# Extra bf16 matmuls on TensorE in the wave loop and in the last backtrack steps of an alignment kernel

### What is the reference?

```python
def _align_one(small, large):
    D = _pairwise_euclidean(small, large)
    R = _dtw_cost(D)             # R[i,j] = D[i,j] + min(up, left, diagonal)
    i_idx, j_idx, valid = _backtrack(R, T_small, T_large)
    contrib = small[i_idx] * valid[:, None]
    return jnp.zeros((T_large, d)).at[j_idx].add(contrib)
...
x = x + tanh(g_xattn[0]) * _L0_xattn_ref(ctx_1024, layernorm(x))
x = x + tanh(g_ffn[0]) * _L0_ffn_ref(layernorm(x), ...)
x = x + tanh(g_xattn[1]) * _L1_xattn_ref(layernorm(x), ctx_1024, ctx_1024, mask, ...)
x = x + tanh(g_ffn[1]) * _L1_ffn_ref(layernorm(x), ...)
```

### Which lines change?

`warm` gets a width. Every `wave` on TensorE with t above 14 ends with spare matmuls of 384 columns into bank 0: one for odd t, two for even t. Each of the last 11 backtrack steps gets, behind its spare matmul of 384 columns, one of 192.

```diff
-            def warm(n, bank):
+            def warm(n, bank, w=384):
 
                 for i in range(n):
-                    pe.matmul(PS[:, bank, 0:384], weigh[:, 0, :], weigh[:].rearrange("p i d -> p (i d)"), start=True, stop=True)
+                    pe.matmul(PS[:, bank, 0:w], weigh[:, 0, :], weigh[:].rearrange("p i d -> p (i d)")[:, 0:w], start=True, stop=True)
...
                 if t % 2 and t >= 5:
                     weighed((t - 5) // 2)
+                if t > 14:
+                    warm(2 - t % 2, 0, 384)
...
                 if i >= NV - 3 - 11:
                     warm(1, 7)
+                    warm(1, 7, 192)
             warm(4, 7)
```

### What did one profiled run look like?

The page is one execution under the profiler, slowest core; times in us unless marked ns, Lnnn a source line. Parts: engine busy times, 40 slices in busy tenths (PEclk is TensorE's granted clock), DMA queues, the critical chain, the costliest instruction groups (busy, mean ns, idle before and its releaser), DMA issues.

```text
span 500.4 us, 7488 instructions
## 1 busy us (share of the span) xinstructions
PE 411.3 (82%) x2651; PEld 268.5 (54%) x2651; DVE 321.0 (64%) x863; ACT 212.3 (42%) x382; POOL 92.6 (19%) x163
## 2 busy tenths in 40 slices
PE   1999673888888778379998999954997589999995
PEld 0344232455555346234975777723876356676764
DVE  4553384889888699965652329488896365845543
ACT  2586363676677311105605434421577424222220
POOL 3700021333333122210010000002666000000000
PEclk9999795555555555555998999975799999999998
DMA  7999788933320133310076000000000000000001
GB/s 246 377 365 295 193 199 169 246 127 131 131 99 0 54 130 129 132 52 0 3 218 239 0 1 0 1 1 1 1 3 1 4 1 0 1 1 2 0 1 37
DMA packets 28057, 44.92 MB, mean 90 GB/s; under 512 B 3183, under 2 KB 25312, under 8 KB 27632
## 3 DMA queue, kind: packets, MB, share of 16 engines
q1 hardware_dynamic: 28016, 44.40, 28.4%
HBM read 38.52 MB, written 5.88 MB: 89 GB/s over the span
## 4 chain that ended last, share of the span: by engine, by line
PE 54%; DVE 17%; DMA 10%; ACT 10%; issue 6%; SPq 1%; DVEq 0%; POOL 0%; ACTq 0%
PE PS L679 11%; DMA dist<-CA 6%; PE PS L689 5%; DVE mrow L1177 5%; PE PS L651 5%; PE PS L857 4%; PE PS L859 4%; PE PS L544 3%; DMA R<-dist 3%; PE PS L807 3%; DVE mrow L1181 3%; PE PS L557 3%; PE PS L559 3%; ACT CA L1040 2%; PE PS L560 2%
## 5 line engine op out<-in xcount | busy, mean ns | idle before, releaser
L544 PEld LDWEIGHTS PS<-R,cst 128*128 128x128 f32 x138 | 37.6, 310 | 42.1 <-issue 39.4
L1243 DVE SCALAR_TENSOR_TENSOR X<-PS,sm,X 128x128 f32<-128x128 f32 x128 | 36.0, 344 | 36.5 <-PE PS L679 36.2
L458 POOL TENSOR_TENSOR diff<-R 128x188 f32<-128x188 f32 x70 | 34.8, 497 | 106.3 <-DVE PS L1141 106.3
L1148 DVE TENSOR_TENSOR_SCAN R<-PS,R 128x188 f32<-128x188 f32 x70 | 42.3, 604 | 16.9 <-ACT R L900 13.2
L544 PE MATMUL PS<-R,cst 128*128 128x1 f32 x138 | 33.3, 310 | 21.6 <-ACT R L900 19.9
L475 POOL TENSOR_TENSOR CA<-CA,mrun 112x2000 f32<-112x2000 f32 x8 | 28.2, 3529 | 98.9 <-DVE mrun L1329 98.9
L1075 ACT ACTIVATE CA<-PS 128x448 f32<-128x448 f32 x32 | 17.4, 543 | 54.8 <-PE PS L859 51.6
L1127 DVE TENSOR_SCALAR CA<-PS,st 128x376 f32<-128x376 f32 x32 | 19.4, 608 | 26.2 <-PE PS L535 23.0
L679 PEld LDWEIGHTS PS<-CA 128*128 128x128 f32 x256 | 31.9, 197 | 7.8 <-issue 4.8
L1381 DVE TENSOR_TENSOR CA<-CA,PS 128x448 f32<-128x448 f32 x32 | 19.7, 620 | 23.6 <-ACT CA L1075 10.9
L528 PE MATMUL PS<-CA,cst 128*64 128x376 f32 x128 | 29.4, 542 | 6.3 <-ACT CA L887 5.6
(11 more groups left out here) (192 smaller groups left out, 809.0 us busy)
## 6 DMA issues: line engine op xcount, KB each, us to landing
VM<-in_ctxT SPq DMA_DIRECT2D x9, 752.0 KB, 10.9
CA<-in_ctx SPq DMA_DIRECT2D x1, 6000.0 KB
R<-in_ctx SPq DMA_DIRECT2D x1, 6000.0 KB
dist<-CA SPq DMA_DIRECT2D x32, 165.4 KB
R<-dist SPq DMA_DIRECT2D x6, 661.5 KB, 9.8
VM<-in_ctxT SPq DMA_DIRECT2D x4, 744.0 KB, 11.1
CA<-in_ctxT SPq DMA_DIRECT2D x3, 752.0 KB, 11.6
CA<-in_w SPq DMA_DIRECT2D x2, 1024.0 KB, 8.2
```

Of the source, the lines that this page charges most:

```text
L458: pool.tensor_tensor(slot(diff[:, (t - 1) // 2 % 3], t - 1), Rv[:, t - 1, 1:SW], Rv[:, t - 1, 0:BR], ALU.subtract).then_inc(v_g, 1)
L544: pe.matmul(PS[:, 7, t:t + 1], C("shift"), Rv[:, t, BR:BR + 1], start=True, stop=True).then_inc(w_shift, 1)
L1148: dve.tensor_tensor_scan(Rv[:, t, 1:SW], slot(best, t), Rv[:, t, 1:SW], Rv[:, t, 0:1], ALU.min, ALU.add).then_inc(w_row, 1)
L1243: ins = dve.scalar_tensor_tensor(X[:, 4 * th + t, :], PS[:, 6 + th, 128 * t:128 * t + 128], cf[:, 4 * th + t, e:e + 1], X[:, 4 * th + t, : ...
```

### What were the times without the change?

| | |
|---|---|
| time, median of 3 runs | 502.7 us (498.64 to 504.88) |
| the profiled execution | 502.19 us, span 500.4 us |
| mean granted TensorE clock | 0.793 of full speed |
| busy share: PE, DVE, ACT, POOL | 82%, 64%, 42%, 19% |
| granted clock, slices 8 to 18 (about 88 to 225 us) | 0.5 |
| granted clock from about 239 us on | 1.0, but for 331 to 358 us and about 399 to 402 us |

### What did the forecast say?

VectorE was taken to pace the waves, TensorE alone the chain behind the backtrack. Saving 4 us in 20 pairs, losing 6 in 9 and saving 5 behind was called net 3 to 5 us less: 498 us, range 487 to 514.

### Did it help?

The edit cost 1.1% of the run time.

The kernel after the change took 505.84 us (median of 26 runs, 500.69 to 510.29), the kernel before 499.57 us on the same occasions (26 runs, 494.54 to 504.88). The ratio is 1.0108 with a 95% interval of 1.0079 to 1.0137: about 1.1% slower, within 2%. The ratios in this document compare fast runs alone and so can differ a little from the quotient of the two medians beside them (here 1.0126). The profiled executions took 502.19 us before and 508.28 us after, each some 2.5 us above its median; the profiled span grew from 500.4 to 506.5 us, by 6.1 us.

A forecast was written before the change was run, and what follows sets the result against it.

The forecast's parts named there:

- that this queue would bring up the clock: Waves and the chain behind the backtrack: the fuller TensorE queue raises the granted clock in part of the waves, and earlier behind.
- 20 of 29 pairs at full clock: Waves: 20 pairs of steps run at full TensorE clock and save 0.2 us each, 4 us in all.
- the price of a clock that stays down: Waves: at clock 0.5 each pair gets 0.97 us more TensorE work and grows by about 0.7 us.
- the way to the slower side: Waves: clock stays at one half, TensorE bounds 29 pairs, 20 us more, 522 us; slower by over 2% had chance 0.19.
- the free time of TensorE in a pair: Waves: TensorE, busy 4.47 of 5.00 us at half clock, has about 0.28 us free in a pair.
- nine pairs at half clock: Waves: 9 pairs stay at half clock and cost 0.7 us each, 6 us in all.
- The doubt that the clock would hold: Waves: full clock doesn't hold throughout, since at twice the speed the same work leaves TensorE half idle.
- What full clock is worth in the waves: Waves: at full clock TensorE's work fits and can at best return VectorE's wait of 0.2 us per pair.
- That the second short spare matmul fits into a backtrack step: Last 11 backtrack steps: the second spare matmul costs about 0.16 us and fits into 0.24 us of idle time.
- a gathering of the path at full clock: Chain behind the backtrack: 12.2 us and the spare matmuls between would halve, up to 7 us saved, 5 counted.

### Why was the prediction wrong?

The forecast was 3 to 5 us less, 498 us from 502.7, by a higher TensorE clock in most of the waves and behind the backtrack. Measured were 6.3 us more, 505.84 against 499.57 us (ratio 1.0108, 1.0079 to 1.0137). The number 505.84 us lies inside the stated range of 487 to 514 us, but the direction was wrong. The sum behind the forecast gives 4 - 6 + 5 = 3 us less, the lower end of what it was said to give, and it started from a median of three runs that lay 3 us above that of 26.

**The main cause.** The wave steps come in pairs: VectorE scans twice, and TensorE hands a column on for each scan and does its other work between. In them the granted clock stayed at 0.5, and at that clock the spare matmuls, whose results nobody reads, make TensorE's in-order queue the bound: by the starts of its matmuls it needs 1.93 us in a pair without the spare ones and 2.89 us with them, and the pair took 2.63 us before. The 0.26 to 0.27 us on top in 26 pairs are 7.0 of the 7.4 us by which the last scan comes later (163.33 and 170.77 us); the other 0.4 us were there before the first spare matmul. With only the waves' spare matmuls the kernel took 507.61 us, ratio 1.0159 (1.0073 to 1.0245); with only the second spare matmul of the last backtrack steps 498.53 us, 0.998 (0.9939 to 1.002). With the waves' spare matmuls cut from 384 to 256 columns the queue needs 2.57 us by the same sum, the pair took 2.62 us, and the kernel 499.21 us, 0.9982 (0.9934 to 1.003).

**The step that failed: that this queue would bring up the clock.** The forecast counted 20 of 29 pairs at full clock; there were none. The clock was at 0.50 from 75 us until 172.7 us, behind the last scan. The change's queue ran from 93.2 to 171 us without a wait, and the clock stayed at 0.5 all the same. Why this queue is not enough stays open. The mechanism itself is real. With three spare matmuls in every wave step, six instead of three in a pair, the clock rose at about 100.5 us and stayed up: the pair fell to 2.34 us, and the kernel took 492.35 us against 498.98, ratio 0.9881 (0.9804 to 0.9959). With four it rose at about 94.7 us, and a single run took 495.1 us. So the same measure at half the amount was not a smaller gain but a loss: below the rise, what goes beyond TensorE's free time is paid in full. The Trainium skill says in "TensorE: Matmul & The Clock Gate", section "What's actually happening", that "the default state is throttled, and activity releases the throttle". The two fuller queues agree; the change's queue, 2.89 us of work in a pair of 2.89 us, ran at 0.50 for 78 us and did not release it, so a queue without a wait was by itself not enough here.

**The step that was mis-sized: the price of a clock that stays down.** As the way to the slower side the prediction named just this, TensorE as the bound of the waves, and gave it 0.7 us in a pair, 20 us in all, 522 us. The measured price is 0.26 to 0.27 us in a pair and 7.0 us. The mis-sized term is the free time of TensorE in a pair: 0.28 us was taken from the busy share (4.47 of 5.00 us), but 0.70 us were free by the starts of its matmuls. A matmul of 376 or 384 columns is listed with 0.47 to 0.53 us at half clock and the next one mostly starts about 0.3 us after it. The Trainium skill's "TensorE: Matmul & The Clock Gate", section "Wait — 56ns, not 53.3ns?", gives the start-to-start time of a cold array as the columns divided by 1.2 GHz; for 384 columns that is an estimate of 0.32 us, and the trace agrees (0.32 us from start to start). The two errors worked against each other: the forecast had nine pairs at half clock cost 6 us, and in fact about 27 pairs paid 7.0 us. That the range held is luck of this kind.

**The doubt that the clock would hold.** The prediction said that at twice the speed the same work leaves TensorE half idle, and that the clock would not hold throughout. With four spare matmuls in wave steps 15 to 24 and the change's two and one from step 25 on, the clock rose at 95 us and fell back at about 133 us in the one profiled execution (495.51 us, the fastest of ten); the median of the ten was 500.33 us, ratio 1.0059 (1.001 to 1.0107). The doubt was right. TensorE was less than half idle, though: half of 2.89 us is 1.45 us of work in a pair of 2.34 us, an estimate. The queue held the clock for some 12 pairs in that execution, so even once the clock was raised the change's queue did not keep it to the end.

**What full clock is worth in the waves.** The prediction put it at VectorE's wait of 0.2 us in a pair. Measured are 2.63 - 2.34 = 0.29 us: the wait goes, and VectorE's scans follow each other every 1.17 us in both halves of the pair.

**The backtrack and the chain behind it.** That the second short spare matmul fits into a backtrack step was right: the steps stayed at 0.77 us. The forecast counted 5 us for a gathering of the path at full clock. From the start of the gathering to the products with the mask it took 13.2 us before and 11.2 us after the change, since the clock was up for some 3 us of it: 2.0 us. The size was right where the clock was up all the way: with the backtrack's part alone one profile has the clock up from about 223.7 us on, and the stretch took 8.0 us, 5.2 us less. But nothing shows that the backtrack's part brings this about. Without it, with the waves' spare matmuls alone, the stretch took 11.3 us; with it and the narrower spare matmuls in the waves 13.1 us; and the median with the backtrack's part alone shows no gain beyond its interval.

### What carries over to other kernels?

Spare matmuls that are to raise TensorE's clock cost nothing while they fit into its free time and cost what goes beyond it after that, while the gain here came all at once. So sum the queue at the low clock against the pace of the stage first (here 1.93 + 0.96 = 2.89 us in a pair of wave steps against 2.63), and if it doesn't fit, it must raise the clock to pay. Try the measure at several amounts before you judge it: 0.64 us of spare work in a pair was free, 0.96 us lost 6 us, and twice that gained 6.6 us. Take TensorE's free time from the starts of its matmuls, never from the sum of their listed lengths.

### What did the runs show of the hardware that was not expected?

- A TensorE queue without a wait for 78 us, from 93.2 to 171 us, stayed at a granted clock of 0.50 (1.2 GHz). The queue with twice the spare matmuls went to 1.00 (2.4 GHz) in about 9 us from its first spare matmul, the one with four in each wave step in about 3 us.
- At the end of the waves the same queue goes on without the fp32 matmuls of one column that hand a column on. The last of them started at 169.94 us, and the clock rose at about 172.7 us. With the spare matmuls cut to 256 columns the last one started at 160.50 us, and the clock rose at about 164.5 us; with the waves' spare matmuls alone the two times are 169.02 and about 173.3 us. Without spare matmuls it did not rise there. Whether these fp32 matmuls hold the clock down in the waves no run tested.
- Once up, after a start with four spare matmuls in each wave step, the clock survived the change's lighter queue for some 27 us in the one execution profiled and then fell to 0.50 in the midst of an unchanged pattern (1.00 at 130 to 132 us, 0.50 at 134 to 136 us). What decided that moment the records don't show.
- The clock in the gathering differed from profile to profile, and not with the backtrack's part: with that part it rose at about 237.6 us and fell again at 241 us after the change, rose at about 223.7 us with the part alone, and with the narrower spare matmuls rose only among the products, at about 236 us; without that part, but with the waves' spare matmuls, it rose at about 238 us. One profile of each leaves open what sets it.
